# SiLU from the tanh of GELU's table set, with one more VectorE operation per half

## The edit

ScalarE takes tanh(x/2) of units 6 and 7 where it took SiLU. VectorE's new `silu` then makes (tanh + 1) x from it and the PSUM bank, and the gating product multiplies by 0.5 as well. The semaphore that frees the banks of units 6 and 7 is VectorE's now, and `silu` stands after `residual`.

```diff
         for u, (name, half, _, _) in enumerate(HIDDEN):
-            if name == "w2":
+            if name != "w2":
+                n_act += 1
+                made_by_act[u] = n_act
+            if name in ("w1", "w2"):
                 n_dve += 1
                 taken[u] = ("hid_dve", n_dve)
             else:
-                n_act += 1
                 taken[u] = ("hid_act", n_act)
...
-                        nc.scalar.activation(hid[name][:, half, :], PS[:, u % H_RING, :],
-                                             ACT.Silu if name == "w1" else ACT.Gelu).then_inc(s["hid_act"], 1)
+                        if name == "w1":
+                            nc.scalar.activation(hid[name][:, half, :], PS[:, u % H_RING, :], ACT.Tanh,
+                                                 scale=0.5).then_inc(s["hid_act"], 1)
+                        else:
+                            nc.scalar.activation(hid[name][:, half, :], PS[:, u % H_RING, :],
+                                                 ACT.Gelu).then_inc(s["hid_act"], 1)
...
+                def silu(g, k):
+
+                    u = last_of["w1"] - 1 + k
+                    dve.wait_ge(s["hid_act"], g * N_ACT + made_by_act[u])
+                    v.scalar_tensor_tensor(hid["w1"][:, k, :], hid["w1"][:, k, :], 1.0, PS[:, u % H_RING, :], ALU.add,
+                                           ALU.mult).then_inc(s["hid_dve"], 1)
+
                 def gated(g, k):
                     u = last_of["w2"] - 1 + k
                     dve.wait_ge(s["h_ready"], g * NHID + u + 1)
-                    dve.wait_ge(s["hid_act"], g * N_ACT + taken[last_of["w1"] - 1 + k][1])
-                    v.tensor_tensor(hid["g1"][:, k, :], PS[:, u % H_RING, :], hid["w1"][:, k, :],
-                                    ALU.mult).then_inc(s["hid_dve"], 1)
+                    dve.wait_ge(s["hid_dve"], g * N_DVE + k + 1)
+                    v.scalar_tensor_tensor(hid["g1"][:, k, :], hid["w1"][:, k, :], 0.5, PS[:, u % H_RING, :], ALU.mult,
+                                           ALU.mult).then_inc(s["hid_dve"], 1)
...
                     if not last:
                         residual(s, g + 1)
+                    silu(g, 0)
+                    silu(g, 1)
                     gated(g, 0)
                     gated(g, 1)
```

More of the change, by code:

```diff
@@ L242, in build @@
         NHID = len(HIDDEN)
-        taken = {}
+        taken, made_by_act = {}, {}
         n_act = n_dve = 0
         for u, (name, half, _, _) in enumerate(HIDDEN):
-            if name == "w2":
+            if name != "w2":
+                n_act += 1
+                made_by_act[u] = n_act
+            if name in ("w1", "w2"):
                 n_dve += 1
@@ L527, in hidden @@
                         if source != "xsT":
-                            pe.wait_ge(s["hid_act"], g * N_ACT + taken[last_of[source]][1])
+                            pe.wait_ge(s["hid_act"], g * N_ACT + made_by_act[last_of[source]])
                         for k in range(halves):
```

## The computation

```python
o0 = _gelu(xf @ e0_up.T) @ e0_down.T
o1 = jax.nn.silu(xf @ e1_w1.T) * (xf @ e1_w2.T) @ e1_down.T
o2 = _gelu(_gelu(_gelu(xf @ e2_l1.T) @ e2_l2.T) @ e2_l3.T) @ e2_l4.T
o3 = _gelu(_gelu(xf @ e3_down.T) @ e3_up.T) @ e3_out.T
moe = wts[:, 0:1] * o0 + wts[:, 1:2] * o1 + wts[:, 2:3] * o2 + wts[:, 3:4] * o3
```

## The kernel as it stood

| what | value |
|---|---|
| median of three runs | 1796.86 us (1793.51 to 1801.91) |
| the profiled execution | 1791.04 us, span 1789.3 us |
| TensorE busy | 1597.3 us (89%) |
| ScalarE busy | 1376.9 us (77%) |
| VectorE busy | 940.0 us (53%) |
| table loads of line 708, 48 | 61.6 us, 1283 ns each |

### Profiler output for the unedited kernel

One profiled execution on the slowest core, in us unless ns is written; L12 is line 12 of the kernel. 1 busy time (PEld: TensorE's weight loads), 2 busy tenths in 40 slices (PEclk: granted clock), 3 DMA queues, 4 the chain that ended last, 5 costly groups with the idle time before them and its releaser, 6 DMA issues.

```text
span 1789.3 us, 36366 instructions
## 1 busy us (share of the span) xinstructions
PE 1597.3 (89%) x12192; PEld 696.9 (39%) x12192; DVE 940.0 (53%) x2419; ACT 1376.9 (77%) x1817; POOL 115.0 (6%) x167
## 2 busy tenths in 40 slices
PE   4599999989999865999999999965999999989999
PEld 3333333335666551222222222244333333356666
DVE  6866766744554494223232323149676666544544
ACT  3699899876556335999999999936889989956554
POOL 2100000000000073000000000002000000000000
PEclk9899999999999977999999999988999999999999
DMA  2000000000000000000000000000000000000000
GB/s 101 2 1 0 0 0 0 0 1 1 1 0 0 1 0 1 1 1 0 0 0 0 0 0 0 0 0 2 1 1 0 0 0 0 1 7 7 12 12 12
DMA packets 2374, 7.52 MB, mean 4 GB/s; under 512 B 640, under 2 KB 768, under 8 KB 1920
## 3 DMA queue, kind: packets, MB, share of 16 engines
q1 hardware_dynamic: 2304, 6.60, 1.0%
HBM read 4.50 MB, written 2.10 MB: 4 GB/s over the span
## 4 chain that ended last, share of the span: by engine, by line
PE 53%; ACT 22%; issue 12%; DVE 9%; ACTq 1%; POOL 1%; DMA 1%; DVEq 0%; POOLq 0%; SPq 0%; PEld 0%; PEldq 0%
ACT probs L672 21%; PE PS L532 15%; PE PS L398 14%; PE PS L425 7%; PE PS L547 6%; PE PS L375 4%; DVE oT L1004 2%; PE PS L385 1%; DVE probs L881 1%; DVE oT L893 1%; DVE qk_all L906 1%; DVE oT L899 1%; PE PS L331 1%; PE PS L508 1%; PE PS L350 1%
## 5 line engine op out<-in xcount | busy, mean ns | idle before, releaser
L672 ACT ACTIVATE probs<-PS 128x1024 f32<-128x1024 f32 (+3 forms) x1280 | 1034.2, 953 | 82.4 <-PE PS L425 70.5
L398 PE MATMUL PS<-probs,VS 128*32 128x512 f32 (+3 forms) x5120 | 602.3, 543 | 25.3 <-DVE oT L1004 22.1
L425 PE MATMUL PS<-EQ,EK 64*128 64x512 bf16 (+3 forms) x2560 | 368.6, 352 | 28.3 <-ACT probs L672 18.1
L532 PE MATMUL PS<-qk_all,w_ffn 128*128 128x512 f32 x544 | 248.2, 606 | 0.2 <-DVE probs L1127 0.2
L425 PEld LDWEIGHTS PS<-EQ,EK 64*128 64x128 bf16 x2560 | 95.5, 93 | 368.8 <-ACT probs L672 304.7
L1031 DVE TENSOR_TENSOR probs<-probs,seen 128x512 f32<-128x512 f32 x256 | 175.8, 687 | 58.8 <-ACT probs L672 55.4
L398 PEld LDWEIGHTS PS<-probs,VS 128*32 128x32 f32 x5120 | 101.6, 108 | 218.6 <-issue 127.2
L375 PE MATMUL PS<-ident_bf,stage 128*128 128x128 bf16 x1536 | 121.9, 226 | 42.2 <-DVE stage L992 42.2
L375 PEld LDWEIGHTS PS<-ident_bf,stage 128*128 128x128 bf16 x1536 | 90.5, 101 | 161.7 <-issue 56.3
L1004 DVE COPY oT<-PS 128x512 f32<-128x512 f32 x96 | 66.2, 690 | 160.9 <-PE PS L398 160.9
L708 ACT ACTIVATE qk_all<-PS 128x512 f32<-128x512 f32 x128 | 74.7, 596 | 96.5 <-PE PS L532 96.2
(11 more groups left out here) (137 smaller groups left out, 1294.1 us busy)
## 6 DMA issues: line engine op xcount, KB each, us to landing
x_all<-x_in SPq DMA_DIRECT2D x2, 1024.0 KB, 6.2
x_out<-x_all SPq DMA_DIRECT2D x8, 256.0 KB, 2.0
w_ffn<-w_ffn_in SPq DMA_DIRECT2D x1, 1986.0 KB, 10.5
w_attn<-w_attn_in SPq DMA_DIRECT2D x1, 256.0 KB, 11.3
ident<-ident_in SPq DMA_DIRECT2D x1, 64.0 KB, 4.3
rope<-rope_in SPq DMA_DIRECT2D x1, 32.0 KB, 7.0
rows<-rows_in SPq DMA_DIRECT2D x1, 1.0 KB, 4.6
gains<-gains_in SPq DMA_DIRECT2D x1, 12.0 KB, 4.2
```

What stands on the lines that cost most here:

```text
L398: ins = nc.tensor.matmul(O_bank[32 * h:32 * h + 32, off:GW], VS[:, par, i, h, :], probs[:, (2 * n + h // 2) % (2 * P_RING), h % 2, off:GW] ...
L425: ins = nc.tensor.matmul(S_ring[ring(u, par)][:, hh, off:GW], keys, queries, start=True, stop=not hidden)
L532: ins = nc.tensor.matmul(PS[:, u % H_RING, :], w_ffn[:, a:a + P], rhs, start=(k == 0), stop=(k == halves - 1))
L672: nc.scalar.activation(probs[:, u % (2 * P_RING), :, off:GW], S_ring[ring][:, :, off:GW], ACT.Exp, scale=SCALE).then_inc(s["exp_done"], 1)
```

## On the chip

The kernel now needs 2.5% more time.

The changed kernel takes 1841.97 us (1840.21 to 1842.79) against 1795.18 us for the kernel before: ratio 1.0252, 95% interval 1.0233 to 1.0272. It is slower. The profiled execution took 1842.58 us with a span of 1840.9 us; before it was 1789.3, so the two traces differ by 51.6 us, a little more than the medians (46.8 us), because the profiled execution of before, 1791.04 us, was faster than each of its four timed runs.

A forecast was written before the change was run, and what follows sets the result against it. The prediction took TensorE to bound the feed-forward hidden units, busy 20.00 us of every 20. A 2.4 us stall in 14 groups, 34 us, on about 1795 us gave 1830 us, range 1818 to 1842.

The forecast's parts named there:

- slower, through that wait: Hidden units, unit 9: TensorE waits for VectorE's first new operation behind the residual, starting at 468.2 instead of 465.72; slower, chance 0.92.
- 2.4 us a group, 34 us in all: Feed-forward hidden units: the stretch ends 2.4 us later in seven of eight groups of two stages, 14 x 2.4 = 34 us.
- after the stall, twelve passes remain and take 5.2 us, "so nothing more is lost": Units 9 to 12: twelve passes take 5.2 us, ending near 473.4 instead of 470.96; units 10 and 11 find banks free.
- the saved table loads lie on no path: ScalarE, hidden units: one load fewer in each of 16 groups, 1.28 us each, 20.5 us in all, none on TensorE's chain.
- The way to the other side: Hidden units: VectorE reaches the new operations before unit 9 is due, no stall, about 1795 us; chance within 0.5% 0.05.

## Looking back

### Why the prediction was right in its mechanism and short in its size

**The main cause.** The change makes VectorE free the PSUM banks of units 6 and 7, and puts that work behind the residual of the next group. TensorE, the bound of the stage, needs the first of these banks for unit 9 and now stands idle ahead of it for 2.00 to 2.30 us in each of 14 groups, 31.5 us in all; in 10 of them its next passes then run partly at a granted clock of 0.50, 1.69 us longer each time. With only the order changed, the SiLU operations ahead of the residual, the kernel took 1797.51 us (ten executions, 1791.73 to 1804.90) in place of 1841.97; with the wait alone put into the kernel before, and nothing else of the change, it took 1848.59 us in place of 1794.75.

**Forecast: slower, through that wait.** This step held. The first new operation was expected to end in the place of the first gating product, and it does: in the trace it starts at 443.52, 0.12 us after the residual's last operation starts, though both tanh were out at 440.85. The Trainium skill, page "TensorE: Matmul & The Clock Gate", section "Architectural detail: the array is 16× 32×32, not 1× 128×128", calls VectorE's queue strictly first in, first out; the trace agrees: the first tanh was out at 439.99, yet VectorE, idle until 441.26, began with the residual then and came to the SiLU operation at 443.52.

**Forecast: 2.4 us a group, 34 us in all.** This term held. Without the slow passes a group went from 26.19 to 28.68 us, 2.49 us more (2.27 in the first group of a stage), and 12 x 2.49 + 2 x 2.27 = 34.4 us.

**Forecast: after the stall, twelve passes remain and take 5.2 us, "so nothing more is lost".** This is the step that failed. It held in 4 of 14 groups (5.42 us). In the other 10 the twelve passes took 7.11 us: in one of them the granted clock was 0.50 from 446 to 448 us, with 1.00 up to the stall and again from 450 to 452 us, and a pass took up to 1201 ns where the usual one shows 592. That is 10 x 1.69 = 16.9 us that the sum left out. The idle time ahead is the cause: with TensorE kept at work by products that nothing reads, in the same wait, every group ran its passes in 5.27 or 5.42 us at a granted clock of 1.00 and the kernel took 1825.70 us. The Trainium skill, page "TensorE: Matmul & The Clock Gate", section "Part 1: The HAM clock gate (the "warmup" mystery)", says that the clock has two states, half and full; the trace agrees with 0.50 and 1.00. That the range (1818 to 1842 us) still held the time, by 0.03 us, is luck: no term of it stood for the lower clock. The 1830 us forecast was 12 us too low and not 17, for the most part because the traced execution of the kernel before, from which the sums here are counted, was 4 us faster than the median of its runs.

**Forecast: the saved table loads lie on no path.** Right for the whole time, wrong in a detail. With the tanh alone, without the added operations, the kernel took 1794.07 us against 1794.75, though ScalarE lost 18 loads (61.6 to 38.5 us), two more than the 16 that were counted. But in the last group of each stage TensorE did wait for them: its 34 passes fell from 15.07 to 14.78 us, 0.6 us in all.

**The way to the other side,** that VectorE reaches the new operations before unit 9 is due, did not occur in this order. With the SiLU operations ahead of the residual it did, and the median was then 0.2% above the kernel before, with single executions from 0.2% below to 0.6% above.

**What stays open:** why 4 of 14 groups kept the full clock. Two of them, the first of each stage, had a shorter idle time (2.00 us), but the other two had 2.29 and 2.30 us like the slow ones. Open too is why, with the SiLU operations ahead of the residual, half of the executions took some 10 us more at a lower mean clock.

### What to carry to other kernels

When an operation that frees a buffer moves to another engine, ask what stands ahead of it there in program order, and when that ends: busy shares (here VectorE at half its time, idle for 5.93 us just before) say nothing on it. Work taken off an engine that the bound hardly waits for is worth next to nothing, here 23 us of ScalarE for 0.6 us. And price a new stall of TensorE as its idle time and the passes behind it: here 2.5 us a group of the first brought another 1.2 on the average (16.9 / 14).

### What the runs showed of the hardware that had not been expected

In a stage that keeps TensorE at 20.00 us of 20 otherwise, the granted clock fell from 1.00 to 0.50 behind 2.29 or 2.30 us without work in 10 of 12 cases, and behind 2.00 us in neither of two. With the wait alone put into the kernel before it fell in 10 of 12 cases behind 2.46 to 2.84 us, and in neither of two behind 2.01 us. In the changed kernel it fell not in the idle time but within the first 1.5 us of the passes behind it (in the group that resumes at 444.27, 1.00 until 445.27 and 0.50 from 445.77). That the shorter idle time is what spared the first groups is not shown. With 0.15 us of idle time or none in its place, the clock stayed at 1.00 in the passes of all 14 groups. Filling a wait with products into an unused PSUM bank gave back 16.3 us with the wait still in place. Tanh needed no load behind GELU: in one group GELU's last operation starts at 468.92 and the first tanh at 469.78, as far apart as the two tanh are (470.64), with no load between.
